# Attention scores of an expert layer as three short-form products of split operands, with the relative-position band staged for 24 tiles

### What does this kernel compute?

```python
# B, S, D = 1, 2048, 128; EA = 8 experts, KA = 2 chosen; HD = 128; MAXP = 64
def _topk_gates(logits, k):
    top_vals, top_idx = jax.lax.top_k(logits, k)
    g = jax.nn.softmax(top_vals, axis=-1)
    onehot = jax.nn.one_hot(top_idx, logits.shape[-1], dtype=logits.dtype)
    return jnp.einsum('...k,...ke->...e', g, onehot)

def _moa(x, gate_w, q_w, q_b, k_w, k_b, v_w, v_b, o_w, o_b, rel_table):
    S_ = x.shape[1]
    gates = _topk_gates(x @ gate_w, KA)
    q = (jnp.einsum('bsd,edh->bseh', x, q_w) + q_b) * HD ** (-0.5)
    k = x @ k_w + k_b
    v = x @ v_w + v_b
    scores = jnp.einsum('bqeh,bkh->beqk', q, k)
    rel_s = jnp.einsum('bqeh,rh->beqr', q, rel_table)
    pos = jnp.arange(S_)
    rel_idx = jnp.clip(pos[None, :] - pos[:, None], -MAXP, MAXP) + MAXP
    scores = scores + jnp.take_along_axis(rel_s, rel_idx[None, None], axis=-1)
    p = jax.nn.softmax(scores, axis=-1)
    ctx = jnp.einsum('beqk,bkh->bqeh', p, v)
    out = jnp.einsum('bqeh,ehd,bqe->bqd', ctx, o_w, gates)
    return out + jnp.einsum('bqe,ed->bqd', gates, o_b)
```

### What does the change do?

The keys are computed in two biased copies instead of three, in full precision, into a buffer that lives until the queries are picked. During the picking of the queries ScalarE rounds each copy, 512 columns at a time, to float32r (`high`), and GpSimd subtracts the rounded from the full one (`low`). In the attention, each tile of queries is split likewise by the two engines, two tiles ahead. A score piece is then three accumulated float32r products, high by high, high by low and low by high, instead of one float32 product. The keys on the tile's diagonal take the copy of one of the two sides, so that a piece is cut at most once, at a multiple of 256 columns; the correction of `near` now covers its middle 128 columns too, and is done in three operations for four tiles. The band is staged in the two halves of the probabilities' buffer and in that of the turned ones, so that 24 tiles are staged before a buffer is used again. Corrections of batch 0 stand before the tile loop, those of batches 1 to 7 in tiles 1 to 7.

```diff
--- before.py
+++ after.py
@@ -843,9 +843,9 @@
 class KeysAndValues:
 
 
-    def __init__(self, src, k_w, k_bias, v_w, v_bias, rel, keys, values, q_bias, scaled_q_bias):
+    def __init__(self, src, k_w, k_bias, v_w, v_bias, rel, full, high, low, values, q_bias, scaled_q_bias):
         self.src, self.k_w, self.k_bias, self.v_w, self.v_bias, self.rel = src, k_w, k_bias, v_w, v_bias, rel
-        self.keys, self.values, self.q_bias, self.scaled_q_bias = keys, values, q_bias, scaled_q_bias
+        self.full, self.high, self.low, self.values, self.q_bias, self.scaled_q_bias = full, high, low, values, q_bias, scaled_q_bias
 
     def allocate(self, nc, ctx, tag, c):
         sem = c.semaphores.of(tag + "keys_")
@@ -869,9 +869,9 @@
         cols = slice(b * QB, (b + 1) * QB)
         if b == 0: act.wait_ge(self.s_bias, 2)
         act.wait_ge(self.s_k, b + 1)
-        act.activation(self.keys[:, 0, cols], self.k_ps[:, b % 2, :], ACT.Identity, bias=self.bias[:, 0:1])
-        act.activation(self.keys[:, 2, cols], self.k_ps[:, b % 2, :], ACT.Identity, bias=self.bias[:, 1:2])
-        act.activation(self.keys[:, 1, cols], self.k_ps[:, b % 2, :], ACT.Identity, bias=self.k_bias).then_inc(self.s_kcopy, 1)
+        for side in range(2):
+            ins = act.activation(self.full[:, side, cols], self.k_ps[:, b % 2, :], ACT.Identity, bias=self.bias[:, side:side + 1])
+        ins.then_inc(self.s_kcopy, 1)
         act.wait_ge(self.s_v, b + 1)
         act.activation(self.values[:, 4 * b:4 * b + 4, :], self.v_ps[:, b % 2, :].rearrange("p (t d) -> p t d", t=4), ACT.Copy).then_inc(self.s_vcopy, 1)
 
@@ -883,6 +883,19 @@
             pool.wait_ge(self.s_vcopy, b + 1)
             piece = self.values[:, 4 * b:4 * b + 4, :]
             pool.tensor_tensor(piece, piece, self.v_bias[:, :].unsqueeze(1).to_broadcast([P, 4, D]), ALU.add).then_inc(self.s_done, 1)
+
+    def start_split(self, sem):
+        self.s_high = sem("high_keys_ready"); self.s_low = sem("low_keys_ready")
+        self.pieces = [(side, slice(b * QB, (b + 1) * QB)) for b in range(NB) for side in range(2)]
+
+    def round_piece(self, act, n):
+        side, cols = self.pieces[n]
+        act.activation(self.high[:, side, cols], self.full[:, side, cols], ACT.Copy).then_inc(self.s_high, 1)
+
+    def make_rests(self, pool):
+        for n, (side, cols) in enumerate(self.pieces):
+            pool.wait_ge(self.s_high, n + 1)
+            pool.tensor_tensor(self.low[:, side, cols], self.full[:, side, cols], self.high[:, side, cols].bitcast(F32), ALU.subtract).then_inc(self.s_low, 1)
 
 
 def top2_gates(nc, tag, c, src, gate_w, n_experts, rows, rows_bf=None, in_parts=False, token_gates=None, meanwhile=None, zeroed=None, keys=None):
...
@@ -1018,6 +1031,7 @@
         q_ps = ctx.enter_context(nc.psum_tensor(tag + "q_ps", [P, 2, QB], F32))
         mask_ps = ctx.enter_context(nc.psum_tensor(tag + "mask_ps", [P, 4, QB], F32))
         s_q = sem("q_ready"); s_copy = sem("q_copied"); s_mask = sem("masks_ready"); s_pick = sem("picked")
+        keys.start_split(sem)
         units = [(b, e) for b in range(NB) for e in range(EA)]
         block = ctx.enter_context(nc.Block())
 
@@ -1040,6 +1054,11 @@
                 act.wait_ge(s_q, i + 1)
                 if i >= 2: act.wait_ge(s_pick, 2 * (i - 1))
                 act.activation(all_q[:, i % 2, :], q_ps[:, i % 2, :], ACT.Identity, scale=float(D) ** -0.5, bias=q_bias(e)).then_inc(s_copy, 1)
+                if 2 <= i < 2 + len(keys.pieces): keys.round_piece(act, i - 2)
+
+        @block.gpsimd
+        def _(pool):
+            keys.make_rests(pool)
 
         @block.vector
         def _(dve):
...
@@ -1075,12 +1094,16 @@
         ps = lambda n, s: ctx.enter_context(nc.psum_tensor(tag + n, s, F32))
         probs = sb("probs", [P, 2, S])
         turned = sb("turned", [P, C, QB])
-        band = turned[:, :, :].rearrange("p (s k) n -> p s (k n)", s=2).rearrange("p s (t w) -> p s t w", w=W)
-        far = sb("far", [P, TILES, 2])
+        spare = turned[:, :, :].rearrange("p (s k) n -> p s (k n)", s=2).rearrange("p s (t w) -> p s t w", w=W)
+        early = probs[:, :, :].rearrange("p s (h t w) -> p (s h) t w", h=2, w=W)
+        def band(b): return spare[:, b - 4, :, :] if b in (4, 5) else early[:, b if b < 4 else b - 4, :, :]
+        far = sb("far", [P, TILES, 3])
         pmax = sb("pmax", [P, 2, C]); negmax = sb("negmax", [P, 2])
         sums = sb("sums", [P, 2, C]); total = sb("total", [P, 2]); weight = sb("weight", [P, 2])
         s_ps = ps("s_ps", [P, C, QB]); turn_ps = ps("turn_ps", [P, 2, QB]); acc = ps("acc", [P, 2, QB])
         s_scores = sem("scores_ready"); s_max = sem("piece_maxima"); s_neg = sem("negmax_ready"); s_exp = sem("probs_ready")
+        q_high = sb("q_high", [P, 2, P], F32R); q_low = sb("q_low", [P, 2, P], F32R)
+        s_qhigh = sem("high_queries_ready"); s_qlow = sem("low_queries_ready")
         staged = sb("staged", [P, 2, P])
         s_step = sem("weight_steps"); s_heads = sem("heads_weighed"); s_back = sem("heads_turned_back"); s_turn = sem("turned")
         s_copy_v = sem("turned_copied_by_vector"); s_copy_a = sem("turned_copied_by_scalar")
@@ -1091,10 +1114,10 @@
         s_zero = sem("corners_zeroed"); s_near = sem("near_ready"); s_added = sem("near_added")
         block = ctx.enter_context(nc.Block())
 
+        def parted(t): return t * P if t % 2 == 0 else (t + 1) * P
         def kinds(t, k0, k1):
-
-            cuts = [k0] + [x for x in (t * P, (t + 1) * P) if k0 < x < k1] + [k1]
-            return [(0 if a < t * P else 1 if a < (t + 1) * P else 2, a, z) for a, z in zip(cuts, cuts[1:])]
+            cuts = [k0] + [parted(t)] * (k0 < parted(t) < k1) + [k1]
+            return [(int(a >= parted(t)), a, z) for a, z in zip(cuts, cuts[1:])]
 
         def near_range(i, k):
             t, k0 = i % NT, k * QB
@@ -1112,7 +1135,7 @@
                                  src).then_inc(s_load[b], 16)
             for b in range(BATCHES):
                 sp.wait_ge(s_copy, 4 * (b + 1))
-                sp.dma_start(band_dram[4 * b:4 * b + 4].rearrange("t p w -> p t w"), band[:, b % 2, :, :]).then_inc(s_store[b], 16)
+                sp.dma_start(band_dram[4 * b:4 * b + 4].rearrange("t p w -> p t w"), band(b)).then_inc(s_store[b], 16)
                 if b: load(b - 1)
             load(BATCHES - 1)
 
@@ -1122,6 +1145,10 @@
             pool.wait_ge(s_zero, 1)
             pool.memset(near[NEAR:P, :, 0:NEAR], 0.0).then_inc(s_zero, 1)
             pool.wait_ge(s_zero, 2)
+            for i in range(TILES):
+                pool.wait_ge(s_qhigh, i + 1)
+                if i >= 2: pool.wait_ge(s_scores, C * (i - 1))
+                pool.tensor_tensor(q_low[:, i % 2, :], queries[:, i // NT, i % NT * P:(i % NT + 1) * P], q_high[:, i % 2, :].bitcast(F32), ALU.subtract).then_inc(s_qlow, 1)
 
         @block.tensor
         def _(pe):
@@ -1129,10 +1156,12 @@
                 slot, t, k0 = i // NT, i % NT, k * QB
                 if i: pe.wait_ge(s_exp, C * (i - 1) + k + 1)
                 else: pe.wait_ge(s_copy, TILES - C + k + 1)
-                q = queries[:, slot, t * P:(t + 1) * P]
-
-                for which, a, z in kinds(t, k0, k0 + QB):
-                    mm = pe.matmul(s_ps[:, k, a - k0:z - k0], q, keys[:, which, a:z], start=(a == k0), stop=True, skip_group_check=True)
+                pe.wait_ge(s_qlow, i + 1)
+                for side, a, z in kinds(t, k0, k0 + QB):
+                    dst = s_ps[:, k, a - k0:z - k0]
+                    pe.matmul(dst, q_high[:, i % 2, :], high[:, side, a:z], start=True, stop=False, skip_group_check=True)
+                    pe.matmul(dst, q_high[:, i % 2, :], low[:, side, a:z], start=False, stop=False, skip_group_check=True)
+                    mm = pe.matmul(dst, q_low[:, i % 2, :], high[:, side, a:z], start=False, stop=True, skip_group_check=True)
                 mm.then_inc(s_scores, 1)
 
             def turn(i, k):
@@ -1174,25 +1203,26 @@
         def _(dve):
             added = [0]
             def side(b):
-                dve.wait_ge(s_far, 4 * b + 4)
+                dve.wait_ge(s_far, 3 * b + 3)
                 dve.wait_ge(s_load[b], 32)
                 if b == 0: dve.wait_ge(s_zero, 2)
-                for t in range(4 * b, 4 * b + 4):
-                    for rows, cols, k in ((slice(0, NEAR), slice(0, NEAR), 0), (slice(NEAR, P), slice(P + NEAR, WINDOW), 1)):
-                        dve.tensor_scalar(near[rows, t, cols], near[rows, t, cols], far[rows, t, k:k + 1], None,
-                                          ALU.subtract).then_inc(s_near, 1)
+                tiles = slice(4 * b, 4 * b + 4)
+                for rows, cols, k in ((slice(0, NEAR), slice(0, NEAR), 0), (slice(0, P), slice(NEAR, P + NEAR), 1), (slice(NEAR, P), slice(P + NEAR, WINDOW), 2)):
+                    part = near[rows, tiles, cols]
```

(58 more changed lines are left out.)

### What did one profiled run look like?

One profiled execution on the slowest core, in us unless ns is written; L12 is line 12 of the kernel. 1 busy time (PEld: TensorE's weight loads), 2 busy tenths in 40 slices (PEclk: granted clock), 3 DMA queues, 4 the chain that ended last, 5 costly groups with the idle time before them and its releaser, 6 DMA issues. The chain is left out here.

```text
span 1905.3 us, 30780 instructions
## 1 busy us (share of the span) xinstructions
PE 1676.6 (88%) x10562; PEld 778.5 (41%) x10562; DVE 1237.7 (65%) x3347; ACT 1048.1 (55%) x1756; POOL 224.6 (12%) x315
## 2 busy tenths in 40 slices
PE   5589999999897688899999989858998989984997
PEld 3222323232433434678878343322222223243664
DVE  2589989898364356655555452458898989936333
ACT  4447767677486554455554433334776767643442
POOL 0200000000161010000000520020000000010563
PEclk9779999899898799999999988967998989996998
DMA  3321111100200214100000000032111110026112
GB/s 125 94 56 32 43 43 43 43 24 24 66 1 0 62 38 122 34 1 1 1 1 1 1 1 1 0 89 62 35 46 46 46 40 29 18 73 181 38 43 92
DMA packets 60771, 80.81 MB, mean 42 GB/s; under 512 B 13472, under 2 KB 41688, under 8 KB 60312
## 3 DMA queue, kind: packets, MB, share of 16 engines
q1 hardware_dynamic: 53760, 68.97, 11.8%
q0 software_dynamic: 2496, 5.14, 1.0%
q10 hardware_dynamic: 4360, 4.73, 0.9%
HBM read 45.56 MB, written 35.56 MB: 43 GB/s over the span
## 5 line engine op out<-in xcount | busy, mean ns | idle before, releaser
L379 ACT ACTIVATE att_probs<-att_s 128x1024 f32<-128x1024 f32 (+3 forms) x640 | 538.4, 899 | 260.0 <-PE att_s L417 196.2
L333 DVE TENSOR_REDUCE att_pmax<-att_p 128x1 f32<-128x512 f32 x768 | 484.4, 683 | 61.8 <-PE att_p L404 57.3
L404 PE MATMUL att_p<-kb,qb 64*128 64x512 bf16 (+3 forms) x1280 | 358.9, 380 | 42.3 <-DVE att_pmax L333 26.2
L436 PE MATMUL att_acc<-att_probs,vb 128*9 128x512 f32 (+3 forms) x2560 | 322.3, 558 | 0.0
L417 PE MATMUL att_s<-qb,kb 64*128 64x512 bf16 (+3 forms) x1280 | 276.0, 375 | 20.4 <-DMA qb<-att_turned 15.2
L404 PEld LDWEIGHTS att_p<-kb,qb 64*128 64x128 bf16 x1280 | 97.1, 95 | 405.5 <-DVE att_pmax L333 229.3
L332 DVE CUSTOM_DVE_ANT_0 att_masked<-att_p,consts 128x128 bf16<-128x128 f32 (+3 forms) x512 | 232.4, 484 | 23.6 <-PE att_p L404 22.0
L1135 PE MATMUL moa_s_ps<-keys,queries 128*128 128x512 f32 (+3 forms) x352 | 133.0, 484 | 7.6 <-ACT moa_probs L1259 6.7
L1152 PEld LDWEIGHTS moa_acc<-values,moa_turned 128*128 128x128 f32 x1024 | 121.5, 192 | 11.6 <-issue 11.0
L1152 PE MATMUL moa_acc<-values,moa_turned 128*128 128x128 f32 x1024 | 124.7, 275 | 0.0
L1259 ACT ACTIVATE moa_probs<-moa_s_ps,moa_negmax 128x512 f32<-128x512 f32 x128 | 86.3, 686 | 49.6 <-DVE moa_negmax L1225 43.2
(11 more groups left out here) (322 smaller groups left out, 2221.4 us busy)
## 6 DMA issues: line engine op xcount, KB each, us to landing
o_parts<-att_o_sb SPq DMA_DIRECT2D x62, 256.0 KB, 2.4
band<-moa_turned SPq DMA_DIRECT2D x8, 512.0 KB, 4.2
exp_w_sb<-in_L_ffn_w SPq DMA_DIRECT2D x4, 1024.0 KB, 9.6
att_strips<-o_parts SPq DMA_DIRECT2D x12, 256.0 KB, 3.6
near<-band SPq DMA_DIRECT2D x16, 192.0 KB, 3.7
kb<-k_rows SPq DMA_DIRECT2D x28, 96.0 KB
qb<-q_rows SPq DMA_DIRECT2D x28, 96.0 KB
choice_rows<-in_empty_rows SPq DMA_DIRECT2D x1, 2515.5 KB, 10.9
```

The source lines that it names most:

```text
L333: else: dve.tensor_reduce(place, p1[:, bank, 0:w], AX.X, ALU.max).then_inc(s_free, 1)
L379: act.activation(probs[:, x%N_PROBS, :, 0:w], s2[:, x%2, :, 0:w], ACT.Exp).then_inc(s_exp, 1)
L404: mm = pe.matmul(p1[:, bank, 0:w], qb[head(h), u, i*P:(i+1)*P], kb[head(h), u, k0:k0+w], start=True, stop=True)
L436: mm = pe.matmul(acc[strip:strip+HD+1, f:QB], vb[:, 2*n+h, t, :], probs[:, e%N_PROBS, h, 0:w], start=(t == 0 or (t == 1 and b > 0)), stop= ...
```

### What were the times without the change?

| | value |
|---|---|
| median time | 1905.91 us (three runs, 1902.53 to 1913.04) |
| time of the profiled execution | 1907.09 us |
| its span | 1905.3 us |
| busy over the span: PE, PEld, DVE, ACT, POOL | 1676.6, 778.5, 1237.7, 1048.1, 224.6 us |
| mean granted TensorE clock, share of 2.4 GHz | 0.918 |
| dense attention, first band product to last score maximum | 738.2 to 1047.4 us |
| granted clock, 740 to 760, 760 to 780, 780 to 1060 us | 0.88, 0.83, 1.00 |

### What happened to the run time?

Faster: a run takes 1.7% less time than it did.

The changed kernel takes 1875.92 us (median of four runs, 1869.75 to 1879.24) against 1908.89 us for the kernel before timed beside it (four runs, 1902.53 to 1913.04). The ratio is 0.9833, 95% interval 0.9807 to 0.9859: 1.7% faster. The two profiled executions differ by 31.1 us of span, 1905.3 against 1874.2 us, and the traces say where. Tiles are counted from the start of the operation that takes the common maximum of a tile (`moa_negmax`), which occurs once in each.

The account below looks back on a forecast made before the run. The prediction took TensorE, without idle time between its matmuls, to bound the steady dense attention of the first expert layer. Its terms summed as 1905.9 - 26 - 8 + 4 = 1876 us, range 1864 to 1893.

Parts of the forecast that it names:

- The short form would stream as bf16 does: Steady dense attention, first expert layer: three passes take 0.66 us a score piece for 0.86, 26 us off TensorE.
- A start without staging waits and with grouped corrections: Start of that attention: band products and tile 1 wait less for staging and VectorE's corrections, about 8 us back.
- The corrections inside tiles 1 to 7: Tiles 1 to 7: larger corrections ahead of the copy a transpose waits for cost about 0.5 us each, 3 us.
- Splitting the keys beside the queries: During the queries, which VectorE bounds: splitting the keys hides, with 1 us lost to GpSimd's interference.
- The other engines would not become the bound: Steady attention: ScalarE and VectorE, about half busy, take the new roundings without becoming the bound.
- The rival, a short form at the pace of the transposes: Score pieces: 1.29 us each at the transposes' pace, 55 us more, about 1956 us; chance of slower 0.10.

### Why was the prediction right in its sum, and where its terms missed?

The forecast was 1876 us, and the kernel takes 1875.92 (0.9833 of before, 0.9807 to 0.9859). The main cause of the gain is that the float32 score product of 512 columns, 0.86 us of an engine without idle time, became three short products of 0.32, 0.23 and 0.23 us. With float32 scores put back and everything else of the change kept, attention took 298.66 us instead of 282.46 and the kernel 1890.48 us. That term is 16.2 us. The rest of the change shortened attention by another 10.5 us, 9.0 of them in the start, and a copy less of the keys shortened the stretch before it by over 3 us (3.4 us before against after, 3.25 us when the copy was put back). That the forecast is hit to the microsecond is luck: two misses of about 5 us cancel, as the sum at the end of this section shows.

- **The short form would stream as bf16 does, 0.22 us for 512 columns, and take 26 us off.** The mechanism was right and the size was not. Short products follow each other at 0.23 us, but the first of each group takes 0.32. A piece with its four transposes takes 1.14 us instead of 1.30, 0.16 us saved instead of 0.20. A tile went from 8.88 to 8.24 us, which would give 0.64 x 31 = 20 us. Of this only 16.2 us arrived: in tiles 1 to 8, where VectorE's corrections delay the copy that TensorE waits for, the short form gained 2.0 us instead of 5.1. The mis-sized term is this one: 26 us forecast, 20 by the measured pace of a tile, 16.2 in all.
- **A start without staging waits and with grouped corrections would give about 8 us.** The first common maximum came 8.8 us sooner after the first band product (22.62 instead of 31.38 us). With the two-batch staging and the old place of the corrections put back, but the corrections still grouped, it came at 30.57 us. So nearly all of it is where the corrections stand and what the band's copies wait for; that they are fewer and grouped, which the forecast gave as part of the reason, can have made at most the other 0.8 us. In that run VectorE waited 0.97 to 1.25 us for a transfer before five of the six groups in the start. The size of the term was right; of its two reasons one was not. A wait that the forecast left out, 3.04 us of TensorE for the first split of the queries, cost the start at most 0.2 us, for with float32 scores and no split it took 22.41 us.
- **The corrections inside tiles 1 to 7 would cost about 0.5 us each, 3 us.** The place and the mechanism were right: they push the copy for which a transpose waits. With them moved behind the last copy of the tile, tiles 1 to 8 took 65.46 us instead of 69.74: the cost was 4.3 us, about 0.6 us a tile. Whole runs could not show it, 1874.44 us with an interval that overlaps. The cost belongs to the short form: with float32 scores and the corrections in the same place, tiles 1 to 7 took 62.93 us, only 0.8 more than seven steady tiles of 8.88. So most of these 4.3 us and the 3.1 us that the short form fell short in tiles 1 to 8 are the same time, seen from two sides.
- **Splitting the keys beside the queries would be hidden, but for 1 us.** It was hidden altogether: from the first query product to the first band product the kernel takes 52.68 us, before 52.69, and 52.68 as well with float32 scores and nothing split.
- **The other engines would not become the bound.** For the steady tiles this held. With one of the three products left out a steady tile still fell from 8.24 to 7.5 us, so there was room. It did not hold in tiles 1 to 7, which stayed at 8.7 to 8.9 us: there VectorE, with the corrections ahead of its copy, sets the pace.
- **A term was missing.** Two key copies instead of three leave ScalarE free sooner for the rows that the queries need. TensorE had waited 2.28 us for them, and afterwards its clock was granted at 0.50 (1.2 GHz) from 678 to 682 us, so that sixteen filler products, whose result nothing reads, took 4.82 us ahead of the first query product. After the change it waits 1.13 and 0.34 us for the rows, the same window has 1.00 (2.4 GHz) and the fillers take 3.45 us. With a third copy written again, read by nobody, the stretch grew from 78.5 to 81.7 us and the clock of 0.50 came back. Before against after, 3.4 us, 2.0 of them are the earlier start of the fillers and 1.4 their clock; a part of the 2.0 is the clock as well, since the last eight products ahead of the fillers took 1.99 us before and twice 0.61 us after. The Trainium skill, "TensorE: Matmul & The Clock Gate", section "What's actually happening", says that the throttled state is the default and activity releases it; this case's windows agree, 0.50 after the wait of 2.28 us and 1.00 where the waits were 1.13 and 0.34 us.
- **The rival, a short form at the pace of the transposes (1956 us), was wrong, and the reason is worth keeping.** The 0.11 us of a transpose of 128 columns was read as the pace at which four-byte data streams. When 16 tiles had short products of 128 columns, these took 0.11 to 0.12 us, and those of 256 columns took the same; a product of 512 took 0.23. Streaming therefore manages 512 columns in 0.23 us, and what a transpose of 128 columns shows is a floor for each product. The Trainium skill, "TensorE: Matmul & The Clock Gate", section "LDWEIGHTS (loading the stationary operand)", gives the columns divided by 1.2 as the ns of a weight load, by which 128 columns are estimated at 107 ns. The traces agree with that number: four transposes in 0.43 to 0.44 us behind a float32 product, and the floor of 0.11 to 0.12. Behind a short product the four take 0.35 to 0.36 us, and the product after them 0.32 instead of 0.23, which makes the difference up. That the floor is the weight load was not tested by itself.

The span's parts add up: 16.2 us from the short form, 10.5 us from the staging, the corrections and the fewer cuts, 3.4 us ahead of the band, and 1.0 us in stretches that the change does not touch, together 31.1 us. Forecast were 26, 8 less 3, and a loss of 1. So in attention 31 us were forecast and 26.7 measured, and outside it a loss of 1 was forecast and a gain of 4.4 measured; misses of 4.3 and 5.4 us all but cancel. In whole runs the gain was 33.0 us for the 30 forecast, since the kernel before, timed beside the change, took 1908.89 us and not the 1905.9 from which the forecast subtracts.

### What carries over to other kernels?

On an engine without idle time, a product in a cheaper form pays its difference times its count, but only in the stretches where that engine sets the period. List the stretches in which another engine's extra work stands ahead of something it waits for, and take the gain out of the sum there. A small operation that moves should go behind the last thing others wait for in its round: 1.5 us of VectorE work cost about 0.6 us a tile ahead of the first maximum, and nothing inside a wait for exponentials. And ask of every operation that a change drops on an idle-looking engine what came right behind it: four dropped copies on ScalarE gave over 3 us, some of it through TensorE's clock.

### What did the runs show of the hardware?

- A float32r product of 512 columns runs 0.23 us behind the previous one, against 0.86 us for the float32 product in the same place; three of them, with operands split into a rounded part and a rest, still save 0.16 us a piece.
- A float32r product of 128 columns is no cheaper than one of 256: behind another product both take 0.11 to 0.12 us, up to 0.13. Cutting a piece into 256 and 256 instead of 128 and 384 saved 0.15 us a tile.
- The first float32r product behind four float32 transposes takes 0.32 us, the transposes behind a float32r product 0.35 us instead of 0.44. Why the cost shifts so was not tested.
- TensorE had waited 2.28 us, worked 1.99 and waited 1.81 more when its sixteen fillers began at a granted clock of 0.50 (1.2 GHz), and they took 4.82 us. With the first wait split into 1.13 and 0.34 us the clock was 1.00 (2.4 GHz) and they took 3.45.
